# Four score tiles of the next batch among this batch's value products, and the line of deviations turned and written tile by tile

## What was changed

On TensorE, the first four score tiles of batch b+1 are issued in iteration b, two after its ninth value product and two after its eleventh, and all 13 value products of the first half of the queries are now in iteration b. On ScalarE `begin_tops` of the next batch comes at the iteration's end, and `copy_queries` after three exponentials and no longer after six. The keys and the broadcast row now lie tile after tile, so `normalise_keys` works on contiguous columns, 512 and then 1152 of them. For this VectorE turns the deviations in blocks of 32 by 32 (`turn_rstd`), and four transfers write them. On VectorE `read_values` to `centre_o` come before the first part of the keys, the statistics of the keys are split 1, 2 and 5 where they were 2, 1, 3 and 2, and the last five stand after `shift_x1`.

```diff
@@ -19,9 +19,13 @@
 PAIRS = (KT + 1) // 2 + QT // 2
 X0 = 2 * (PAIRS - 1)
 NS = 2 * PAIRS
-KEY_PARTS = ((0, 6), (6, KT))
+
+EARLY = 4
+KEY_PARTS = ((0, EARLY), (EARLY, KT))
 NK = len(KEY_PARTS)
 GROUPS = 4
+
+BLOCK = 32
 SHIFT_ROWS = 2
 EPS = 1e-5
 GATE_FLOOR = 44.0
@@ -128,7 +132,7 @@
 
         stats = two("stats", [P, PAIRS, 6])
         spread = sb("spread", [P, NS])
-        rstd = two("rstd", [P, NS])
+        rstd, rstd_t = two("rstd", [P, BLOCK]), sb("rstd_t", [P, BLOCK])
         log_rstd = two("log_rstd", [P, KT])
         rstd_rows = sb("rstd_rows", [P, KP])
         keys_t = two("keys_t", [P, KP])
@@ -263,13 +268,15 @@
 
 
                 p = c.parity
-                sp.wait_ge(combined, c.upto(COMBINED, K_RSTD))
-                sp.dma_start(rstd_line[p].rearrange("(p t) -> p t", t=KT), rstd[p][:, 0:KT]).then_inc(line_out[p], 16)
+                sp.wait_ge(rstd_turned, c.upto(1, 1))
+                line = rstd_line[p].rearrange("(t g j) -> g t j", t=KT, j=BLOCK)
+                for g in range(P // BLOCK):
+                    sp.dma_start(line[g], rstd_t[g * BLOCK:g * BLOCK + KT, :]).then_inc(line_out[p], 16)
 
             def read_rows(c):
 
                 p = c.parity
-                sp.wait_ge(line_out[p], c.loads(16))
+                sp.wait_ge(line_out[p], c.loads(16 * (P // BLOCK)))
                 sp.dma_start(rstd_rows[:, :], rstd_line[p].unsqueeze(0).broadcast_to([P, KP])).then_inc(rows_in[p], 16)
 
             def store(c):
@@ -347,6 +356,7 @@
                 if not c.first(2):
 
                     pool.wait_ge(logs_done, c.shift(-2).upto(1, 1))
+                    pool.wait_ge(rstd_turned, c.shift(-2).upto(1, 1))
                     pool.wait_ge(zq_done, c.shift(-2).upto(1, 1))
                 nc.gpsimd.tensor_tensor(rstd[p][:, xs], spread[:, xs], minus_half[:, :].broadcast_to([P, QT]),
                                         ALU.pow).then_inc(combined, 1)
@@ -531,17 +541,12 @@
             def iteration(b):
                 nxt, prev, old = b.shift(1), b.shift(-1), b.shift(-2)
 
-                for i in range(0, 2):
-                    do(scores, b, i)
-                for n in range(11, KT):
-                    do(pv, prev, 0, n)
-                for i in range(2, 6):
+                for i in range(EARLY, 6):
                     do(scores, b, i)
                 do(transpose_y, old)
-                for i in range(6, 8):
-                    do(scores, b, i)
+                do(scores, b, 6)
                 do(queries, nxt)
-                for i in range(8, 10):
+                for i in range(7, 10):
                     do(scores, b, i)
                 do(receptance_and_key, old)
                 for i in range(10, KT):
@@ -556,13 +561,21 @@
                     do(pv, prev, 1, n)
                 for n in range(BANKS):
                     do(shift_scores, b, n)
-                for n in range(0, 4):
+                for n in range(0, 2):
                     do(pv, b, 0, n)
                 do(transpose_queries, nxt)
-                for n in range(4, 8):
+                for n in range(2, 7):
                     do(pv, b, 0, n)
                 do(value, old)
-                for n in range(8, 11):
+                for n in range(7, 9):
+                    do(pv, b, 0, n)
+                for i in range(0, 2):
+                    do(scores, nxt, i)
+                for n in range(9, 11):
+                    do(pv, b, 0, n)
+                for i in range(2, EARLY):
+                    do(scores, nxt, i)
+                for n in range(11, KT):
                     do(pv, b, 0, n)
 
             run_pipeline(pe, iteration)
@@ -687,7 +700,6 @@
                 do(load_keys, new)
                 if b.known and b.n == -1:
                     gates()
-                do(begin_tops, b)
                 do(normalise_x1, old)
                 do(logarithms, b)
                 do(copy_y, old)
@@ -695,11 +707,12 @@
                 do(gate_and_relu, old)
                 do(zero_half, b)
                 do(copy_top_rows, b)
-                for n in range(0, 6):
+                for n in range(0, 3):
                     do(exponentials, b, n)
                 do(copy_queries, nxt)
-                for n in range(6, KT):
+                for n in range(3, KT):
                     do(exponentials, b, n)
+                do(begin_tops, nxt)
 
             run_pipeline(act, iteration)
 
@@ -778,6 +791,14 @@
                     if j == PAIRS - 1:
                         last.then_inc(stats_done, 1)
 
+            def turn_rstd(c):
+
+                dve.wait_ge(combined, c.upto(COMBINED, K_RSTD))
+                if not c.first(1):
+
+                    dve.wait_ge(line_out[c.shift(-1).parity], c.shift(-1).loads(16 * (P // BLOCK)))
+                nc.vector.transpose(rstd_t[:, :], rstd[c.parity][:, :]).then_inc(rstd_turned, 1)
+
             def normalise_keys(c, n):
                 p, tiles = c.parity, slice(*KEY_PARTS[n])
                 if n == 0:
@@ -785,9 +806,8 @@
                     dve.wait_ge(ct_in[p], c.loads(16))
                     if not c.first(2):
                         dve.wait_ge(scores_done, c.shift(-2).upto(KT, KT))
-                nc.vector.tensor_tensor(keys_t[p][:, :].rearrange("d (t p) -> d p t", t=KT)[:, :, tiles],
-                                        ct[p][:, :].rearrange("d (p t) -> d p t", t=KT)[:, :, tiles],
-                                        rstd_rows[:, :].rearrange("d (p t) -> d p t", t=KT)[:, :, tiles],
+                columns = slice(tiles.start * P, tiles.stop * P)
+                nc.vector.tensor_tensor(keys_t[p][:, columns], ct[p][:, columns], rstd_rows[:, columns],
                                         ALU.mult).then_inc(keys_done, 1)
 
             def maximum(c, bank):
@@ -924,24 +944,24 @@
                 do(maximum, b, 3)
                 do(mix, old, 0)
                 do(maximum, b, 4)
+                do(turn_rstd, nxt)
                 do(mix, old, 1)
-                do(statistics, new, range(0, 2))
                 do(maximum, b, 5)
                 do(join_maxima, b)
                 do(maximum_of_last, b)
-                do(statistics, new, range(2, 3))
+                do(statistics, new, range(0, 1))
                 do(split_maximum, b)
-                do(statistics, new, range(3, 6))
-                do(normalise_keys, nxt, 0)
+                do(statistics, new, range(1, 3))
                 do(read_values, prev, 1)
                 do(plus_b3, prev)
                 do(statistics_o, prev)
                 do(centre_o, prev)
-                do(statistics, new, range(6, PAIRS))
+                do(normalise_keys, nxt, 0)
                 do(add_residual, prev)
                 do(statistics_x1, prev)
                 do(normalise_keys, nxt, 1)
                 do(shift_x1, prev)
+                do(statistics, new, range(3, PAIRS))
                 do(gated_value, old)
                 do(final, old)
 
@@ -964,7 +984,7 @@
         "x": x,
         "x_t": x.transpose(0, 2, 1),
         "ctx": tiled.transpose(0, 2, 1, 3),
-        "ctx_t": tiled.transpose(0, 3, 2, 1).reshape(B, D, KP),
+        "ctx_t": padded.transpose(0, 2, 1),
         "g_xattn": given("g_xattn"),
         "g_ffn": given("g_ffn"),
         "inv_scale": given("L0_xattn_inv_scale_factor"),
```

More of the change, by code:

```diff
@@ L183, in build @@
         logs_done = sem("logs_done")
+        rstd_turned = sem("rstd_turned")
         keys_done = sem("keys_done")
@@ L319, in _ @@
             nc.gpsimd.memset(zeros[:, :], 0.0).then_inc(pool_consts, 1)
+            for p in range(2):
+                nc.gpsimd.memset(rstd[p][:, :], 0.0).then_inc(pool_consts, 1)
             pool.wait_ge(ident_set, 1)
@@ L322, in _ @@
                                     pattern=[[-1, P]], channel_multiplier=1).then_inc(ident_set, 1)
-            pool.wait_ge(pool_consts, 5)
+            pool.wait_ge(pool_consts, 7)
             def stand_alone():
@@ L624, in zero_half @@
                 if c.first(1):
-                    act.wait_ge(pool_consts, 5)
+                    act.wait_ge(pool_consts, 7)
                 nc.scalar.activation(half_ps, zeros[:, :], ACT.Copy).then_inc(half_zeroed, 1)
@@ L745, in query_constants @@
                 dve.wait_ge(ident_set, 2)
-                dve.wait_ge(pool_consts, 5)
+                dve.wait_ge(pool_consts, 7)
                 nc.vector.tensor_scalar(minus_ones[:, :], zeros[:, 0:P], -1.0, None, ALU.add).then_inc(q_consts, 1)
```

## The program it belongs to

```python
x = _layernorm(x)                      # then, per batch, in cross attention:
q = _layernorm(query, ln1_w, ln1_b)
k = _layernorm(key, ln2_w, ln2_b)
v = _layernorm(value, ln3_w, ln3_b)
probs = softmax(einsum('bqd,bkd->bqk', q, k) / inv_scale, axis=2)
out = _layernorm(einsum('bqk,bkd->bqd', probs, v), ln4_w, ln4_b)
x = x + tanh(g_xattn) * out
# and then, with xr, xk = mixes of _layernorm(x) and its row before:
x = x + tanh(g_ffn) * sigmoid(xr @ W_r.T) * (square(relu(xk @ W_k.T)) @ W_v.T)
```

## The kernel as it stood

| What | Value |
|---|---|
| time before, median (lowest to highest) | 369.32 us (368.83 to 371.32) |
| the profiled execution: time, span | 370.93 us, 369.1 us |
| granted clock of TensorE, mean | 0.948 |
| TensorE busy, share of the span | 279.5 us, 76% |
| VectorE busy | 262.6 us, 71% |
| ScalarE busy | 188.3 us, 51% |
| GpSimd busy | 129.4 us, 35% |
| VectorE `keys_t` of 768 and of 896 elements a partition (L788), mean | 1501 and 1738 ns |
| VectorE `tops` of 512 and `joined` of 256 elements (L801, L807), mean | 684 and 425 ns |
| VectorE pair statistics (L777), mean; in a run of three, each | 415 ns; 1.07 us / 3 |
| TensorE idle just before value products (L473), all 16 batches | 21.8 us |
| VectorE idle until GpSimd's root for `shift` (L888) | 12.9 us |
| queue of `rstd_line`, issue of one transfer | 0.34 us |

### One profiled run, no edit

How to read it: one execution, slowest core, us unless ns; L and a number is a source line. 1 busy time by engine, 2 the same in 40 slices (tenths; PEclk the granted TensorE clock), 3 DMA queues, 4 the chain that set the end, 5 groups by cost and what they waited for, 6 DMA issues and landing times.

```text
span 369.1 us, 6370 instructions
## 1 busy us (share of the span) xinstructions
PE 279.5 (76%) x1712; PEld 234.2 (63%) x1712; DVE 262.6 (71%) x630; ACT 188.3 (51%) x499; POOL 129.4 (35%) x203
## 2 busy tenths in 40 slices
PE   0012889888889797989897979888888889899633
PEld 0012668777777676777776868777777777777522
DVE  0164566879797979797888887788878796875241
ACT  0030161656565656556565745474656565756413
POOL 1041441352526171717070716244343526212010
PEclk9999969999999999989999998999999989999665
DMA  7937618261717171727272634536372703000000
GB/s 227 164 113 214 207 47 265 78 204 46 249 61 242 61 241 72 228 92 226 94 226 95 204 117 118 202 102 218 83 237 64 244 13 81 29 15 2 14 5 24
DMA packets 47554, 48.22 MB, mean 131 GB/s; under 512 B 5297, under 2 KB 43441, under 8 KB 47537
## 3 DMA queue, kind: packets, MB, share of 16 engines
q10 hardware_dynamic: 29184, 27.27, 23.5%
q1 hardware_dynamic: 18352, 20.76, 18.9%
HBM read 45.81 MB, written 2.20 MB: 130 GB/s over the span
## 4 chain that ended last, share of the span: by engine, by line
PE 61%; issue 13%; DVE 13%; ACT 8%; DMA 2%; POOL 2%; ACTq 1%; DVEq 0%; POOLq 0%
PE n_ps L473 23%; PE s_ps L425 22%; PE s_ps L408 6%; ACT probs L643 5%; DVE tops L801 4%; PE n_ps L516 3%; PE s_ps L448 3%; DVE mixed_r L898 2%; DVE joined L807 2%; DVE joined L813 2%; PE n_ps L485 2%; PE s_ps L527 1%; DMA rstd_rows<-rstd_line 1%; POOL rstd L353 1%; PE n_ps L513 1%
## 5 line engine op out<-in xcount | busy, mean ns | idle before, releaser
L473 PE MATMUL n_ps<-raw,probs 128*128 128x130 f32 (+1 forms) x832 | 127.6, 295 | 21.8 <-ACT probs L643 20.4
L473 PEld LDWEIGHTS n_ps<-raw,probs 128*128 128x128 f32 (+1 forms) x832 | 114.3, 203 | 35.7 <-ACT probs L643 27.9
L425 PE MATMUL s_ps<-q,keys_t 128*128 128x256 f32 x416 | 105.4, 389 | 6.5 <-DVE keys_t L788 6.2
L425 PEld LDWEIGHTS s_ps<-q,keys_t 128*128 128x128 f32 x416 | 75.5, 196 | 15.1 <-issue 6.5
L388 POOL TENSOR_SCALAR ve<-st 128x2 f32<-128x2 f32 x32 | 23.1, 721 | 174.9 <-DVE st L860 152.7
L643 ACT ACTIVATE probs<-s_ps,log_rstd 128x256 f32<-128x256 f32 x208 | 79.0, 488 | 9.4 <-PE s_ps L448 9.4
L801 DVE TENSOR_TENSOR tops<-tops,s_ps 128x512 f32<-128x512 f32 x80 | 54.7, 684 | 36.3 <-PE s_ps L425 35.9
L788 DVE TENSOR_TENSOR keys_t<-ct,rstd_rows 128x768 f32<-128x768 f32 (+1 forms) x32 | 51.8, 1620 | 8.4 <-DMA rstd_rows<-rstd_line 8.4
L777 DVE BATCH_NORM_STATS2 stats<-raw 128x6 f32<-128x256 f32 x112 | 42.0, 415 | 0.1
L353 POOL TENSOR_TENSOR rstd<-spread,minus_half 128x13 f32<-128x13 f32 x16 | 38.7, 2418 | 0.0
L485 PE MATMUL n_ps<-q_matrix,xt 128*128 128x129 f32 x64 | 10.3, 286 | 20.4 <-DVEq L751 20.4
(11 more groups left out here) (84 smaller groups left out, 340.7 us busy)
## 6 DMA issues: line engine op xcount, KB each, us to landing
raw<-in_ctx ACTq DMA_DIRECT2D x16, 832.0 KB, 5.7
ct<-in_ctx_t ACTq DMA_DIRECT2D x16, 832.0 KB, 5.2
rstd_rows<-rstd_line SPq DMA_DIRECT2D x16, 832.0 KB, 4.3
xq<-in_x SPq DMA_DIRECT2D x16, 128.0 KB, 3.8
xt<-in_x_t SPq DMA_DIRECT2D x16, 128.0 KB, 4.0
out_x<-result SPq DMA_DIRECT2D x16, 128.0 KB, 3.4
rstd_line<-rstd SPq DMA_DIRECT2D x16, 6.5 KB, 1.8
bc<-in_w SPq DMA_DIRECT2D x2, 64.0 KB, 8.3
```

Of the source, the lines that this page charges most:

```text
L425: nc.tensor.matmul(scores_at(i), keys_t[p][:, i * P:(i + 1) * P], q[p][:, :], start=i % 2 == 0, stop=True, skip_group_check=True).then_inc ...
L473: last = nc.tensor.matmul(u_ps, probs[c.parity][0:r, i, t * P:(t + 1) * P], raw[c.place][0:r, i, :], start=n == 0, stop=n == KT - 1, skip_ ...
```

## Expected

TensorE was taken to set the end in most of the period, with VectorE's maxima and mixes beside it. A gain of 3.5 us over all batches less 0.7 us at the start gave 369.3 - 2.8 = 366.5 us, range 360 to 373.

## On the chip

Change in run time: +5.0%.

The changed kernel takes 388.67 us (median of four runs; 387.70 to 389.13) against 370.29 us of the kernel before (four runs; 368.83 to 371.32): a ratio of 1.0496, with a 95% interval of 1.0446 to 1.0546. It is slower by 18.4 us.

What follows compares the result with a forecast made beforehand.

Steps and rivals of the forecast that it cites:

- That TensorE comes to the tenth score tile about 0.7 us earlier: On TensorE: reading value products before the keys cuts 1.07 us idle by about 0.7 us; score tiles fill its exponential waits.
- That most of the 0.7 us is handed back by statistics, deviations and turning: VectorE's late statistics delay GpSimd's deviations; the turning waits for them ahead of the mix, leaving about 0.2 us a batch.
- The contiguous keys: On VectorE: the two key parts cost about 0.7 and 1.35 us instead of 1.49 and 1.74, saving 1.2 us a batch.
- The strongest way to the other side: Statistics hold the maxima and GpSimd 0.4 us a batch longer than summed, moving mix and last scores: 374 us.
- Two sums: The forecast's totals: 0.2 us kept a batch given as 3.5 us in all, and 0.4 us a batch longer given as 374 us.
- The 0.7 us that the start was to cost: At the kernel's start, the turning and four writes of 0.34 us lengthen the way to the first keys, costing 0.7 us.

## Looking back

### Why the prediction was wrong

The prediction said 366.5 us, a gain of 0.8%; the kernel took 388.67 us, 5.0% more than before. The main cause is that the second feed-forward mix on VectorE, whose end releases the last score tiles of a batch, ends later. In two batches at full clock, one of each kernel, it ends 1.14 us later, and the batch is longer by the same 1.14 us (20.13 instead of 18.99). The new orders on TensorE and ScalarE bring the maxima on VectorE late (0.61 us), and the turning and a collision with GpSimd's sum `xb` add 0.53. Over twelve batches of the profiles the batches at full clock are 0.98 us longer in the mean, and that accounts for 11.7 of the 12.9 us lost there. The rest is the clock: a wait on TensorE is followed by a fall to half clock in 6 of the twelve batches instead of 3.

The runs bear this out. With the wait filled by unused products the changed kernel took 380.28 us (ratio 1.0268 instead of 1.0496). With the turning of the deviations behind the second mix as well it took 374.78 us (1.0120), and with the eighth score tile before the query products and the loads before the tops it took 365.83 us (0.9877). Taken off in that order, the falls of the clock are worth 2.3 hundredths of the ratio, the turning 1.5, and the two orders 2.4. The three sum to 6.2 where the loss was 5.0, as the last kernel is also free of the falls that the kernel before has. So the 2.3 are what the falls cost the changed kernel, and more than they added to it.

- **That TensorE comes to the tenth score tile about 0.7 us earlier: this step failed first.** TensorE finished the tenth tile 0.46 us later (15.25 instead of 14.79 us into the batch). The idle time before the value products did shrink, from 1.07 to 0.2 us at the first one. But behind it TensorE is held by the exponentials: they come 0.38 us apart, a value tile takes 0.22 us, and a second wait grew from 0.56 to 0.78 us. The first six score tiles were done only 0.2 us earlier (12.19 instead of 12.39 us). That was lost again, and more, at the wait for `y` and the query products. The prediction filled the waits with score tiles and left out that only two of the four fit before the exponentials end.
- **That most of the 0.7 us is handed back by statistics, deviations and turning: the path is right in part, the reason is not.** VectorE reached its first maximum 0.43 us later in the batch (forecast: 0.37), but it then waits 0.80 us for scores before the fourth bank's, so that this delay is not what held the maxima. The deviations were put 0.6 us later than before, and they came 1.15 us later; yet the turning never waited for them in the twelve batches. What their delay did was to move GpSimd's `xb`, which follows them, onto the second mix: the mix took 0.95 us instead of 0.53. With the turning moved behind it the mix began first, took 0.48 us, and the batch took 19.54 us instead of 20.13. With TensorE's and ScalarE's orders as before, VectorE did wait for the deviations (0.34 to 0.43 us in most batches), and that kernel took 381.07 us (1.0348). Both paths ended within 0.2 us of each other in the changed kernel, so that what either is worth depends on which is taken off first.
- **What the sum did not have: the orders on TensorE and ScalarE.** The diff shows that the query products pass ahead of the eighth score tile, and that ScalarE begins the tops of the next batch before it issues the loads. The prediction took both as free. The loads (0.56 and 0.78 us of issue) queue behind the tops, and `y` behind them, so that ScalarE does nothing for 1.19 us; the fourth bank's maximum started 0.9 us later. Putting both back, with the clock kept up and the turning late, took 9.0 us off, 8.2 of them in the twelve batches, where the turning had given 2.9.
- **What the sum did not have: TensorE's clock.** Falls of 3.4 us to the lower of the two levels (1.2 GHz) stood in the profile before as well, at three places between 60 and 340 us of the span; after the change there are 8. A fall costs about 0.8 us in a batch of the changed kernel, and hides gains elsewhere: with the turning moved alone, batches at full clock became up to 0.6 us shorter and the time did not change (386.47 us, ratio 1.0521).
- **The contiguous keys were sized rightly** (0.69 and 1.34 us for 0.7 and 1.35), but VectorE's 1.2 us a batch lay off the path: VectorE's idle time before the maxima rose from 36.3 to 50.1 us.
- **The strongest way to the other side**, statistics that hold GpSimd and the maxima 0.4 us longer a batch, ended in the right place, a late mix and late last scores, with its size a third of what came. Its cause was not the main one: with VectorE's order put back alone the deviations ended 1.26 us earlier, the two batches without a fall still took 20.0 and 20.1 us, and the kernel took 411.10 us.
- **Two sums are a little off**: 0.2 us in each of 16 batches is 3.2 us and not 3.5, and 0.4 us in each leads to 372.9 us and not 374. The 0.7 us that the start was to cost no run shows by itself: the last maximum of the first batch began 2.4 us earlier (43.0 instead of 45.4 us into the span), that of the third 1.4 us later. None of this matters beside the miss of 22 us.

What stays open: how the 2.4 hundredths divide between the query products and the loads, and what the filled wait would do for the kernel before, which was not tried. The kernel at 365.83 us is 1.2% faster than the kernel before, but its batches at full clock are as long (19.02 and 19.07 us in the mean). So this gain is, as far as the profiles show, that of the falls it avoids.

### What to carry to other kernels

When work is moved forward on one engine, follow what now stands in front of the instruction whose end releases the next stage, on every engine in its own program order, with waits and issues of loads among it; the work that was moved is seldom what costs. Count the waits that a new order opens on TensorE, also short ones: a group of matmuls whose mean grows while its shape stays is a sign to look at the granted clock. A delay that nobody waits for can still move one engine's work onto another's, and lengthen one of the two. Before an edit is judged by the total, read the length of a batch at full clock and the number of falls apart, since an edit that shortens one can be swallowed by the other.

### What the runs showed of the hardware

- In the changed kernel TensorE's clock fell to half for 3.4 us right behind waits of 0.45, 0.21 and 0.79 us. Behind a wait of 1.90 us it was at half for 7 us. Adding 17.7 us of unused products in the wait took the falls away in all twelve batches and made the kernel 8.4 us faster.
- The falls do not come in every batch: with nearly the same waits (0.20 and 0.78 us in a batch without one), 6 of twelve batches had one, and the others ran at full clock.
- A mix on VectorE with two operands in SBUF took 0.95 us beside a sum of GpSimd that reads SBUF, and 0.48 us alone. Which of the two grew went with which began first: with the sum 0.05 us ahead, mix 0.95 and sum 0.72 us; with the mix 0.08 us ahead, mix 0.48 and sum 0.99 us. GpSimd's small step on two columns took 1.09 us beside the keys and 0.22 us alone. The page of the Trainium skill "SBUF — State Buffer" (section "Who interferes with whom") says that a VectorE instruction with two inputs in SBUF contends with a GpSimd instruction that reads SBUF, and these rows agree.
- An issue of a load on ScalarE's queue delayed nothing in the kernel before, where one (0.56 us) fell among running exponentials and the other (0.35 us) into a wait for scores. In the changed kernel two of them (0.56 and 0.78 us) stood between the tops and `y`, and left ScalarE idle for 1.19 us.
